# Layer 0's selective scan: seven of sixteen states through the transposed path, two through GpSimd

**Trace summary.** The page is one execution under the profiler, slowest core; times in us unless marked ns, Lnnn a source line. Parts: engine busy times, 40 slices in busy tenths (PEclk is TensorE's granted clock), DMA queues, the critical chain, the costliest instruction groups (busy, mean ns, idle before and its releaser), DMA issues. The chain is left out here.

```text
span 11643.2 us, 127487 instructions
## 1 busy us (share of the span) xinstructions
PE 9657.6 (83%) x40424; PEld 4934.7 (42%) x40424; DVE 8690.8 (75%) x6770; ACT 6247.6 (54%) x12085; POOL 7374.1 (63%) x3924
## 2 busy tenths in 40 slices
PE   7887887788788688788778878879898898969897
PEld 3443443343344244344334434424333333329897
DVE  5996997799699599699869969967576666761112
ACT  4775774676577477577557757757343333330000
POOL 3994994798599199499559949945454554630000
PEclk8998998999899799899889989989898989989998
DMA  3664663565466266466446646620323232320001
GB/s 118 213 214 142 216 214 128 181 215 193 163 216 208 103 216 213 145 213 213 150 157 213 215 142 215 212 87 27 91 78 102 81 98 81 98 89 2 2 2 59
DMA packets 519484, 1666.10 MB, mean 143 GB/s; under 512 B 72976, under 2 KB 110832, under 8 KB 517368
## 3 DMA queue, kind: packets, MB, share of 16 engines
q1 hardware_dynamic: 463448, 1505.83, 38.3%
q0 software_dynamic: 55296, 151.07, 4.4%
HBM read 1542.11 MB, written 114.31 MB: 142 GB/s over the span
## 5 line engine op out<-in xcount | busy, mean ns | idle before, releaser
L1025 POOL TENSOR_TENSOR s_prod<-s_hs,s_cs 128x1024 f32<-128x1024 f32 x2048 | 4775.2, 2364 | 227.6 <-PE p_banks L829 146.8
L829 PE MATMUL p_banks<-s_prod,s_ident 128*128 128x512 f32 x8192 | 3882.8, 611 | 6.8 <-POOL s_prod L1025 6.3
L829 PEld LDWEIGHTS p_banks<-s_prod,s_ident 128*128 128x128 f32 x8192 | 1555.1, 198 | 1539.6 <-issue 1432.3
L884 ACT ACTIVATE p_banks<-s_work,s_a_neg 128x1024 f32<-128x1024 f32 x1408 | 1563.6, 1110 | 908.8 <-DVE s_hs L999 897.4
L1949 POOL DMA_INDIRECT s_corners<-corner_table,s_index x1152 | 1178.6, 1023 | 956.4 <-POOLq L52 455.1
L999 DVE TENSOR_TENSOR_SCAN s_hs<-p_banks,s_carry,s_dbu 128x1024 f32<-128x1024 f32 x768 | 1778.7, 2333 | 0.0
L906 ACT ACTIVATE s_gate<-s_gate,s_b_cols 128x128 f32<-128x128 f32 x5120 | 1616.1, 386 | 0.3
L1017 POOL TENSOR_TENSOR s_dbu_pool<-s_dbu_pool,s_work 128x1024 f32<-128x1024 f32 x384 | 906.0, 2359 | 769.0 <-DVE s_work L976 769.0
L960 DVE TENSOR_TENSOR s_dbu<-s_work,p_banks 128x1024 f32<-128x1024 f32 x1024 | 1224.0, 1195 | 47.2 <-PE p_banks L771 46.4
L999 DVE TENSOR_TENSOR_SCAN s_hs<-s_gate,s_carry,p_banks 128x1024 f32<-128x1024 f32 x480 | 1123.1, 2340 | 34.9 <-issue 29.0
L771 PE MATMUL p_banks<-s_split,s_select 96*128 96x512 bf16 x2048 | 651.1, 401 | 559.7 <-DVE s_work L950 479.8
(11 more groups left out here) (271 smaller groups left out, 12399.0 us busy)
## 6 DMA issues: line engine op xcount, KB each, us to landing
s_cs<-bc_rows SPq DMA_DIRECT2D x2048, 512.0 KB, 4.4
s_dbu_pool<-bc_rows SPq DMA_DIRECT2D x384, 512.0 KB
s_split<-bc_parts SPq DMA_DIRECT2D x384, 64.0 KB, 3.5
s_x<-x_after_layer SPq DMA_DIRECT2D x48, 512.0 KB, 5.9
s_corners<-corner_table,s_index POOLq DMA_INDIRECT x1152
corner_table<-s_corners SPq DMA_DIRECT2D x8, 2178.0 KB
s_u<-x SPq DMA_DIRECT2D x32, 512.0 KB, 6.1
gate_kept<-s_gate SPq DMA_DIRECT2D x32, 512.0 KB, 2.6
```

Source lines behind the costliest of these rows:

```text
L829: last = pe.matmul(y_ps[:, j, :], ident[:, :], prod[:, s % PROD_BUFS, half_of(j)], start=(n == 0), stop=(n == N - 1))
L884: act.activation(decay_of(s), delta[:, g % 2, :], ACT.Exp, scale=a_neg[:, k * N + n:k * N + n + 1]).then_inc(st["da_done"], 1)
L1025: pool.tensor_tensor(prod[:, s % PROD_BUFS, :], hs[:, s % STATES, :], cs[:, s % C_BUFS, :], ALU.mult)\
```

**Old kernel.**

| | before |
|---|---|
| time, median of 3 (lowest to highest) | 11636.84 us (11629.08 to 11640.93) |
| the profiled execution's own time | 11644.83 us |
| span in the profile | 11643.2 us |
| mean granted TensorE clock | 0.917 of full speed |
| busy: TensorE / VectorE / ScalarE / GpSimd | 83% / 75% / 54% / 63% of the span |

**Reference program.**

```python
def selective_scan(u, delta, A, Bs, Cs, Dp):
    ...
    def step(h, inp):
        u_t, d_t, B_t, C_t = inp
        dA = jnp.exp(d_t[..., None] * A)
        h = dA * h + (d_t * u_t)[..., None] * B_t[:, :, None, :]
        return (h, jnp.einsum('bkdn,bkn->bkd', h, C_t))
    _, ys = lax.scan(step, h0, (uT, dT, BT, CT))
    return jnp.moveaxis(ys, 0, -1) + Dp[None, :, :, None] * u
```

**Patch.** The states on the transposed path become 1, 3, 5, 8, 10, 12, 14 (before: 2, 5, 8, 11, 14), those on GpSimd 6 and 15 (before: 1, 7, 12). VectorE is left with the seven states 0, 2, 4, 7, 9, 11, 13 (before eight: 0, 3, 4, 6, 9, 10, 13, 15). The columns of B are copied in two strided copies in place of one. In `turns`, state 2's turn at `b_ps` comes a quarter of a step later, so that it falls into the next round of the issuing loop; ScalarE takes the copy `copy_v` of the next piece ahead of the step's decay. VectorE's own loop, with `keep_y` in it, is not edited.

```diff
-    ON_TURN = (2, 5, 8, 11, 14)
+    ON_TURN = (1, 3, 5, 8, 10, 12, 14)
...
-                        dve.tensor_copy(b_cols[:, q, :, :, :],
-                                        rows[:, :, :, ON_TURN[0]:ON_TURN[-1] + 1:ON_TURN[1] - ON_TURN[0]])\
+                        dve.tensor_copy(b_cols[:, q, :, :, 0:3], rows[:, :, :, ON_TURN[0]:ON_TURN[2] + 1:2])
+                        dve.tensor_copy(b_cols[:, q, :, :, 3:7], rows[:, :, :, ON_TURN[3]:ON_TURN[6] + 1:2])\
                            .then_inc(st["cols"], 1)
...
-            ON_POOL = (1, 7, 12)
+            ON_POOL = (6, 15)
+            ROW_LATER = 2
...
-            turns = sorted([(s, "b", s) for s in dve_steps]
+            turns = sorted([(s + (0.25 if s % N == ROW_LATER else 0), "b", s) for s in dve_steps]
...
                     for s in range(S):
                         g, n = s // N, s % N
+                        for at in turns_between(s + 1, s + 2):
+                            if turns[at][1] == "v":
+                                take(at)
                         if s + 1 < S:
                             decay(s + 1)
                         if s >= 1:
                             carry_on(s - 1)
                         for at in turns_between(s + 1, s + 2):
-                            take(at)
+                            if turns[at][1] != "v":
+                                take(at)
```

**Outcome.** Change in run time: +0.27%.

The changed kernel takes 11669.36 us (median of 10 runs, 11664.67 to 11675.03), the kernel before 11637.54 us (10 runs): ratio 1.0027, interval 1.0017 to 1.0036. It is slower by 32 us; a gain of 93 us was forecast.

A forecast was written before the change was run, and what follows sets the result against it. The prediction took VectorE, busy 98.80 of 100 us, to bound the kernel. At most 143 us won from products, less about 50 us of waits, left about 93 us: 11,544 us, between 11,490 and 11,645 us 8 times in 10.

The forecast's parts named there:

- VectorE sets the pace: In layer 0's scan VectorE was taken as the limit, busy 98.80 of 100 us, ahead of GpSimd at 97.02.
- one product fewer: VectorE loses one of eight products per piece, 1.12 us each; over 128 pieces at most 143 us, all on the path.
- GpSimd would not become the limit: GpSimd loses one of twenty operations of 2.36 us a piece, so it stays just behind VectorE.
- ScalarE and TensorE have room on average: Per piece, ScalarE rises from about 35 to at most 41.5 of 46 us, TensorE from about 40.6 to at most 45.
- VectorE's further wait at the piece's boundary: Around the piece's boundary, slack under one step makes VectorE wait 0.3 to 0.5 us more a piece, about 50 us in all.
- The other way out: TensorE reaches state 2's row late; VectorE waits 1.6 us a piece, 205 us lost, about 11,700 us; slower: chance 0.15.

**Why the prediction was wrong.**

The main cause of the measured outcome: with the change VectorE waits 1.84 us a piece on average (1.76 in the piece looked at) for TensorE to spread state 2's row of B, because TensorE, in order, runs the two matmuls of an older sum first. With the row issued ahead of that sum and all else as changed, the wait is 0.65 us on average (0.54 in the piece looked at) and the kernel takes 11529.58 us, 140 us less than the changed kernel's 11669.36 and 0.9% less than the kernel before (interval of the ratio 0.9893 to 0.9927). With the row's later turn alone undone, so that the row stands ahead of the turning back too, it takes 11532.70 us.

Point by point:

- That VectorE sets the pace and that one product fewer is worth 1.12 us a piece, at most 143 us in all, fits the runs. After the change a product still goes from start to next start in 1.14 us (487.36 to 488.50). With the row ahead of the sum a piece inside a round takes 46.60 us in place of 47.62, and the kernel gains 109 us against the kernel before, although a wait of half a microsecond a piece is left.
- That GpSimd would not become the limit was right: it fell from 97.0 to 90.5 us of 100 in the stretch compared.
- That ScalarE and TensorE have room on average was right: ScalarE 82 and TensorE 85 us of 100 after the change. For TensorE some luck may be in it: its busy time was put at up to 45 of 46 us a piece, and it did not grow at all, while the granted clock of that stretch rose from 0.95 to 1.00, which the prediction did not foresee.
- The step that failed came next: the prediction put VectorE's further wait at the piece's boundary at 0.3 to 0.5 us a piece, 50 us in all, and gave no working for it. The place was right and the term was mis-sized. Over the 112 pieces that lie inside the rounds VectorE's idle time in the trace went from 0.59 us a piece to 1.84, so 1.25 us more, a little over the 1.12 us of the product that was taken away.
- It could have been sized from the order of TensorE's list. State 0's scan and the next product start 2.24 us apart when nothing waits. TensorE's starts in the changed kernel are 482.42 for the next piece's rows, 484.13 for the turning back, 485.01 for the sum, 486.73 for the row, and VectorE's product starts at 487.36. So the turning back takes 0.88 us, the sum 1.72 and the row 0.63 until VectorE has it: 3.23 us, a wait of one microsecond even if the rows were through when the scan begins. They were not: the scan begins at 483.28, 0.85 us of the rows were left, and the wait behind the 2.24 us comes to 1.84.
- The other way out that the prediction named, TensorE reaching state 2's row only behind a turning back and a sum, is what happened, with 1.76 us where it assumed 1.6; the chance of a slower kernel was put at 0.15. Of the two things it named, the sum is the cause: with the row ahead of both the wait is 0.55 us, with the row ahead of the sum alone 0.54 us. Its 11,700 us were too many because it took the whole wait as added; VectorE's small waits in the kernel before (0.59 us a piece) are gone in the changed kernel.

The account, from the two traces: a piece inside a round takes 47.74 us after and 47.62 before (mean of 112 pieces); 1.12 less for the product and 1.25 more of idle time make 0.13 us more, where 0.12 was measured. That is 13 us in 112 pieces. The first pieces of the eight rounds take 2.2 us more each, 18 us; the stretch from a round's last `soft_sum` (VectorE's operation once a piece) to the end of its last scan takes 1.28 us less, 10 us. Together that is 21 us of the 22.4 by which the two profiled executions differ (spans of 11643.2 and 11665.6 us). The medians differ by 32 us: the profiled execution of the kernel before was 7 us above its median, with three of its eight rounds 3.7 us longer than the other five. The 10 us between the two differences are not accounted for.

That TensorE did not step around the sum can be read in the trace: of the row's instructions only the first weight load started before the sum was through (486.30 us, while the sum's matmuls went from 485.01 to 486.73); the row's matmuls started behind it. The Trainium skill, Perfetto Trace Analysis, "Per-engine timelines", says that TensorE's queue reorders in a limited way, pulling weight loads ahead of running matmuls; the trace agrees. It also says that a matmul's end in a profile is an estimate, which is why the wait is read here from VectorE's start (487.36) and not from the end shown for the row.

The sum weighs much in front of a row since it is four times as long: 1.72 us from its start to the row's, against 0.43 us from the row's start to the next matmul's, 0.215 us for each 512 columns of bf16. The Trainium skill, TensorE: Matmul & The Clock Gate, Part 1, gives 215.7 ns from start to start for 512 columns at 2.4 GHz; the rows of B agree. The float32 sum takes four times that, 0.86 us, for each of its two matmuls of 512 columns.

**What to carry to other kernels.**

When work moves from the engine that sets the pace to engines with room on average, count the in-order list of the engine that feeds it between two uses, not its mean share: at 85% busy TensorE cost a wait in every piece because one sum of 1.72 us stood ahead of a row of B of 0.6 us that was wanted sooner. Work that someone waits for at once goes ahead of work that has a buffer of steps. A gain that does not appear is looked for as one wait of the pacing engine, and the trace's list of its waits names it in one line.

**What the runs showed of the hardware.**

More work on TensorE went with a higher granted clock: 0.95 before and 1.00 after over the 500 us stretch (window, us, PE, PEld, DVE, ACT, POOL busy, clock, DMA share, GB/s), first of the kernel before:

```profile
350.00:850.00 500.00, 426.87 (x1377) 208.11 (x1376) 492.98 (x274) 374.39 (x804) 484.78 (x210) 0.95 0.63 212
```

and of the kernel after:

```profile
350.00:850.00 500.00, 424.08 (x1523) 212.58 (x1522) 481.52 (x264) 419.61 (x974) 462.61 (x200) 1.00 0.60 202
```

So 146 more matmul records took no more busy time. Before the change TensorE stood up to 3.9 us once a piece ahead of a row. In the piece shown it stood 3.83 us, and 1.5 us after it went on, its granted clock was at 0.50, the lower of its two levels (1.2 GHz of 2.4), for over 3 us:

```profile
545.43 0.61 PE L771 MATMUL p_banks<-s_split,s_select 96*128 96x512 bf16 x2 [3.83 <-DVE s_work L950]
...
546.75 5.72 PE L829 MATMUL p_banks<-s_prod,s_ident 128*128 128x512 f32 x9
```

```profile
546.95:550.30 3.35, 3.35 (x5) 1.29 (x4) 3.35 (x3) 2.41 (x6) 2.57 (x2) 0.50 0.59 196
```

Nine records of the sums took 5.72 us there, against eight in 3.60 us elsewhere in the same piece. After the change TensorE's longest wait in the stretch is 1.7 us.

The longest wait alone does not decide it, however. In the kernel that differs from the changed one only in that ScalarE's copy stands behind the decay again, TensorE's longest wait is 1.6 us, and yet the clock fell once a piece; over the 500 us it was 0.97 (first TensorE's longest waits, then a fall, then the 500 us):

```profile
PE p_banks L790 <- DVE s_hs L1000: 42.6, 47, 1.6
...
545.75:549.10 3.35, 3.17 (x5) 1.48 (x6) 3.35 (x3) 1.26 (x3) 0.57 (x1) 0.50 0.73 245
...
350.00:850.00 500.00, 440.08 (x1522) 219.47 (x1521) 481.51 (x264) 420.81 (x976) 460.14 (x199) 0.97 0.59 201
```

What made the clock rise with the change stays open; no run varied TensorE's waits alone.
